# Spreading the next block's score matmuls between the two output projections, and giving the projections separate PSUM banks

## The edit

The six score groups of the next block no longer stand together ahead of the first projection. Three come before it, the fourth between the two projections, the fifth and sixth behind the second one. The four exponentials are spread in the same way, so that the third follows the first norm's ScalarE steps and the fourth the second norm's. The first projection keeps banks 7 and 6; the second one takes banks 4 and 5. VectorE's statistics of the first half now wait for that half alone. The second projection's spill to DRAM is issued by ScalarE behind the fourth exponential.

```diff
--- before.py
+++ after.py
@@ -374,28 +374,6 @@
             wait("sync", "sT", ctx_T)
             load_q(qt + 2)
 
-        if qt + 1 < NQ:
-            nqcols = QB + ((qt + 1) % 2) * 2048
-            wait("tensor", "q%d" % ((qt + 1) % 2), qload[qt + 1])
-            cs = [0] * max(NHS, 2)
-            ce = [0] * NHE
-            wait("tensor", "sC", exp_v[NKT - 2])
-            cs[0] = scores_mms(0, nqcols)
-            wait("tensor", "sC", exp_v[NKT - 1])
-            cs[1] = scores_mms(1, nqcols)
-            for kk in range(NHE):
-                wait("scalar", "sT", cs[kk])
-                wait("scalar", "sT", kt_T[NKT - 4 + kk])
-                ce[kk] = c_op("activation",
-                              A[:, EB + (kk % 4) * 256: EB + (kk % 4 + 1) * 256],
-                              pb[kk % 2][:, 0:256], AF.Exp, inc=True,
-                              scale=1.0 / 32.0, bias=SM[:, 0:1])
-                if kk + 2 < NHS:
-                    wait("tensor", "sC", ce[kk])
-                    cs[kk + 2] = scores_mms(kk + 2, nqcols)
-            carry_exp = tuple(ce)
-            carry_sc = tuple(cs)
-
         wait("vector", "sT", ctx_T)
         v_op("drain")
         v_op("reciprocal", FP[:, 0:256], pb[6][:, 0:256])
@@ -412,16 +390,43 @@
             bank_free[2 + i] = ("sV", relv)
         bank_free[6] = ("sV", relv)
 
-        wait("tensor", "wo", wout_done)
-        wait("tensor", "sV", relv)
-        for sub in range(2):
+        do_hoist = qt + 1 < NQ
+        if do_hoist:
+            nqcols = QB + ((qt + 1) % 2) * 2048
+            cs = [0] * max(NHS, 2)
+            ce = [0] * NHE
+
+            def mk_ce(kk):
+                wait("scalar", "sT", cs[kk])
+                wait("scalar", "sT", kt_T[NKT - 4 + kk])
+                return c_op("activation",
+                            A[:, EB + (kk % 4) * 256: EB + (kk % 4 + 1) * 256],
+                            pb[kk % 2][:, 0:256], AF.Exp, inc=True,
+                            scale=1.0 / 32.0, bias=SM[:, 0:1])
+
+            wait("tensor", "q%d" % ((qt + 1) % 2), qload[qt + 1])
+            wait("tensor", "sC", exp_v[NKT - 2])
+            cs[0] = scores_mms(0, nqcols)
+            wait("tensor", "sC", exp_v[NKT - 1])
+            cs[1] = scores_mms(1, nqcols)
+            ce[0] = mk_ce(0)
+            if NHS > 2:
+                wait("tensor", "sC", ce[0])
+                cs[2] = scores_mms(2, nqcols)
+            if NHE > 1:
+                ce[1] = mk_ce(1)
+
+        def do_outproj(sub, bk0, bk1, defer_spill=False):
             tt = qt * 2 + sub
             slot = tt % 2
             xchan = "xr%d" % slot
             wait("tensor", xchan, xrl_t[slot])
             wait("tensor", "sV", boutb_v)
-            opv = 0
-            for half, pbi in ((0, 7), (1, 6)):
+            if sub == 0:
+                wait("tensor", "wo", wout_done)
+                wait("tensor", "sV", relv)
+            opvh = [0, 0]
+            for half, pbi in ((0, bk0), (1, bk1)):
                 sem, val = bank_free[pbi]
                 wait("tensor", sem, val)
                 for c in range(NCH):
@@ -433,14 +438,16 @@
                 t_mm(pb[pbi][:], IDT[:],
                      A[:, 15360 + slot * 1024 + half * 512: 15360 + slot * 1024 + (half + 1) * 512],
                      False, False)
-                opv = t_mm(pb[pbi][:], ONE_T[0:1, :],
-                           BOUTB[0:1, half * 512:(half + 1) * 512],
-                           False, True, inc=True)
+                opvh[half] = t_mm(pb[pbi][:], ONE_T[0:1, :],
+                                  BOUTB[0:1, half * 512:(half + 1) * 512],
+                                  False, True, inc=True)
+            opv = opvh[1]
             xres_free[slot] = opv
+            wait("vector", "sT", opvh[0])
+            v_op("drain")
+            v_op("bn_stats", BN[:, 0:6], pb[bk0][:])
             wait("vector", "sT", opv)
-            v_op("drain")
-            v_op("bn_stats", BN[:, 0:6], pb[7][:])
-            bnv0 = v_op("bn_stats", BN[:, 6:12], pb[6][:], inc=True)
+            v_op("bn_stats", BN[:, 6:12], pb[bk1][:])
             v_op("drain")
             bnv = v_op("bn_aggr", BN[:, 12:14], BN[:, 0:12], inc=True)
             wait("scalar", "sV", bnv)
@@ -451,17 +458,43 @@
                        inc=True, scale=-0.5)
             wait("vector", "sC", crv)
             v_op("tensor_scalar", A[:, 15360 + slot * 1024: 15360 + slot * 1024 + 512],
-                 pb[7][:], BN[:, 12:13], BN[:, 14:15],
+                 pb[bk0][:], BN[:, 12:13], BN[:, 14:15],
                  ALU.subtract, ALU.mult)
             hv = v_op("tensor_scalar", A[:, 15360 + slot * 1024 + 512: 15360 + (slot + 1) * 1024],
-                      pb[6][:], BN[:, 12:13], BN[:, 14:15],
+                      pb[bk1][:], BN[:, 12:13], BN[:, 14:15],
                       ALU.subtract, ALU.mult, inc=True)
-            bank_free[7] = ("sV", hv)
-            bank_free[6] = ("sV", hv)
-            wait("scalar", "sV", hv)
-            h_spill[slot] = dma("scalar", "h%d" % slot,
-                                hsp_d[tt * 128:(tt + 1) * 128, :],
-                                A[:, 15360 + slot * 1024: 15360 + (slot + 1) * 1024])
+            bank_free[bk0] = ("sV", hv)
+            bank_free[bk1] = ("sV", hv)
+            if not defer_spill:
+                wait("scalar", "sV", hv)
+                h_spill[slot] = dma("scalar", "h%d" % slot,
+                                    hsp_d[tt * 128:(tt + 1) * 128, :],
+                                    A[:, 15360 + slot * 1024: 15360 + (slot + 1) * 1024])
+            return hv, tt, slot
+
+        do_outproj(0, 7, 6)
+        if do_hoist:
+            if NHS > 3:
+                wait("tensor", "sC", ce[1])
+                cs[3] = scores_mms(3, nqcols)
+            if NHE > 2:
+                ce[2] = mk_ce(2)
+        hv1, tt1, slot1 = do_outproj(1, 4, 5, defer_spill=True)
+        if do_hoist:
+            if NHS > 4:
+                wait("tensor", "sC", ce[2])
+                cs[4] = scores_mms(4, nqcols)
+            if NHE > 3:
+                ce[3] = mk_ce(3)
+            if NHS > 5:
+                wait("tensor", "sC", ce[3])
+                cs[5] = scores_mms(5, nqcols)
+            carry_exp = tuple(ce)
+            carry_sc = tuple(cs)
+        wait("scalar", "sV", hv1)
+        h_spill[slot1] = dma("scalar", "h%d" % slot1,
+                             hsp_d[tt1 * 128:(tt1 + 1) * 128, :],
+                             A[:, 15360 + slot1 * 1024: 15360 + (slot1 + 1) * 1024])
 
         while (ha_next + 1) * QC <= (qt + 1) * 256:
             qh = ha_next
```

## The program it belongs to

```python
qkv = x @ W_qkv + b_qkv
q, k, v = jnp.split(qkv, 3, axis=-1)
scores = jnp.einsum('bqd,bkd->bqk', q, k) * inv_sqrt_d
attn = jax.nn.softmax(scores, axis=-1)
ctx = jnp.einsum('bqk,bkd->bqd', attn, v)
...
x = _layernorm(x + (ctx @ W_out + b_out), axis=-1)
```

## Baseline

| what | before |
|---|---|
| time, median of 3 runs | 2562.06 us (2560.51 to 2573.25) |
| time of the profiled execution | 2550.52 us |
| span of its slowest core | 2548.9 us |
| PE busy | 1997.5 us (78%) |
| DVE busy | 514.5 us (20%) |
| ACT busy | 558.3 us (22%) |
| PE's share of the chain that ended last | 64% |
| attention stage, 560 to 1730 us: PE busy, granted clock | 1042.76 of 1170 us, 0.94 |

### Its profile

The page is one execution under the profiler, slowest core; times in us unless marked ns, Lnnn a source line. Parts: engine busy times, 40 slices in busy tenths (PEclk is TensorE's granted clock), DMA queues, the critical chain, the costliest instruction groups (busy, mean ns, idle before and its releaser), DMA issues.

```text
span 2548.9 us, 35729 instructions; the slowest of 8 cores (2538.7 to 2548.9 us)
## 1 busy us (share of the span) xinstructions
PE 1997.5 (78%) x13216; PEld 1325.1 (52%) x13216; DVE 514.5 (20%) x840; ACT 558.3 (22%) x1121; POOL 257.8 (10%) x441
## 2 busy tenths in 40 slices
PE   0598899988988899888988899888267776776565
PEld 0243344666866677666866677666143424342222
DVE  0010010011001110111001110111232424342655
ACT  0112223111211122111211122111053434332000
POOL 0000000000000000000000000000033324242442
PEclk9998899999989999999999999999655656555876
DMA  9534422200001000010000100000649788787997
GB/s 140 83 52 81 66 43 50 59 26 22 14 18 38 26 12 15 26 38 17 18 18 26 33 19 13 26 17 6 125 124 173 180 173 184 180 174 180 307 311 245
DMA packets 225669, 213.82 MB, mean 84 GB/s; under 512 B 147104, under 2 KB 171680, under 8 KB 225184
## 3 DMA queue, kind: packets, MB, share of 16 engines
q0 software_dynamic: 98384, 109.21, 22.5%
q10 hardware_dynamic: 36864, 67.13, 7.4%
q1 hardware_dynamic: 90256, 35.20, 6.4%
HBM read 161.28 MB, written 75.50 MB: 93 GB/s over the span
## 4 chain that ended last, share of the span: by engine, by line
PE 64%; DMA 19%; DVE 6%; SPq 4%; issue 3%; DVEq 1%; ACT 1%; POOL 1%; ACTq 0%; POOLq 0%
PE pb L125 56%; PE pb L122 8%; DMA intersp<-arenaB 8%; DMA arenaC<-hsp 8%; SPq L111 4%; DVE arenaB L132 2%; DMA qsp<-qstage 2%; DVE arenaA L132 1%; DVEq L134 1%; DVE arenaA L134 1%; DVE bnbuf L134 1%; DMA xbf<-x 1%; POOL arenaB L111 1%; DVE arenaC L134 1%; ACT bnbuf L134 0%
## 5 line engine op out<-in xcount | busy, mean ns | idle before, releaser
L125 PE MATMUL pb<-arenaA 128*128 128x512 bf16 x1856 | 480.0, 403 | 192.2 <-DMA arenaA<-xbf 93.0
L125 PE MATMUL pb<-arenaA,arenaC 128*128 128x256 bf16 x4120 | 562.5, 282 | 77.9 <-DVE arenaA L132 77.9
L125 PE MATMUL pb<-arenaA,arenaB 128*128 128x256 bf16 (+1 forms) x4032 | 575.5, 287 | 13.0 <-DMA arenaA<-qsp 6.3
L125 PEld LDWEIGHTS pb<-arenaA,arenaC 128*128 128x128 bf16 x4120 | 414.2, 101 | 144.4 <-issue 84.6
L125 PEld LDWEIGHTS pb<-arenaA,arenaB 128*128 128x128 bf16 (+1 forms) x4032 | 412.0, 105 | 116.0 <-issue 58.4
L132 ACT ACTIVATE arenaA<-pb,smalls 128x256 bf16<-128x256 f32 x512 | 242.8, 474 | 776.8 <-PE pb L122 776.8
L125 PEld LDWEIGHTS pb<-arenaA 128*128 128x128 bf16 x1856 | 184.1, 102 | 435.9 <-issue 249.5
L125 PE MATMUL pb<-arenaB 128*128 128x512 bf16 (+1 forms) x384 | 165.7, 524 | 147.9 <-DMA arenaC<-hsp 75.0
L134 DVE RECIPROCAL arenaF<-pb 128x256 f32<-128x256 f32 x16 | 28.1, 1758 | 921.9 <-PE pb L122 921.9
L125 PEld LDWEIGHTS pb<-arenaB 128*128 128x128 bf16 (+1 forms) x384 | 41.4, 113 | 264.2 <-issue 253.1
L122 PE MATMUL pb<-arenaA,arenaB 128*128 128x256 bf16 (+1 forms) x576 | 165.2, 287 | 0.0
(11 more groups left out here) (54 smaller groups left out, 1116.7 us busy)
## 6 DMA issues: line engine op xcount, KB each, us to landing
arenaC<-hsp POOLq DMA_DIRECT2D x160, 256.0 KB, 3.6
intersp<-arenaB ACTq DMA_DIRECT2D x128, 256.0 KB, 3.4
arenaB<-intersp POOLq DMA_DIRECT2D x128, 256.0 KB, 8.2
arenaB<-f POOLq DMA_DIRECT2D x128, 128.0 KB, 5.0
y<-arenaF ACTq DMA_DIRECT2D x32, 512.0 KB, 8.6
xbf<-x POOLq DMA_DIRECT2D x4, 2048.0 KB, 22.9
qsp<-qstage ACTq DMA_DIRECT2D x64, 128.0 KB, 2.1
arenaA<-qsp SPq DMA_DIRECT2D x16, 512.0 KB, 3.9
```

The costliest lines, as they stand in the source:

```text
L125: e.matmul(o, l, r, start=st, stop=sp))
```

## On the chip

Change in run time: -4.4%.

| | before | after |
|---|---|---|
| time, median of 10 runs each | 2560.86 us | 2449.07 us |
| ratio of the undisturbed runs, 95% interval | 1 | 0.956 (0.9543 to 0.9577) |
| one block of the attention stage, mean of 8 cores | 81.95 us | 74.99 us |
| the last block's end, mean of 8 cores | 22.58 us | 16.85 us |

A forecast was written before the change was run, and what follows sets the result against it. The prediction took TensorE to set the time, with waits for VectorE at block ends and low clock behind them. Fifteen blocks give 105 us and the last about 6: 2562 - 111 = 2451 us, range 2430 to 2482.

The forecast's parts named there:

- The middle wait: Between a block's two projections: TensorE's 4.19 us wait goes, as banks 4 and 5 are free.
- Three gaps instead of two: At a block's end: about 2.3 us idle for the division, some 1.7 for an exponential, 0.6 before the next block.
- What the clock gives back: At the next block's start low clock costs about 1.5 us; short waits give back about half the possible clock saving.
- The sum: Attention stage: 7 us for each of fifteen blocks, 105 us, about 6 for the last, 111 us in all.
- Slower in the end?: Block end: three short gaps hold the clock at half through 14.7 us of work, about 2650 us, chance 0.02.

## Review

### Why the prediction was right

Predicted were 2451 us (2430 to 2482) with 0.96 for faster; measured were 2449.07 us. The main cause of the gain is that the second projection no longer writes the banks that the first one's layer norm still reads. With that alone put into the old kernel the time fell to 2454.87 us, a ratio of 0.9565 (0.9545 to 0.9586), against 0.956 (0.9543 to 0.9577) for the whole change.

- **The middle wait.** The prediction said that the second projection would follow the first with no wait and at full clock, since banks 4 and 5 are free. So it was: in the old kernel TensorE waited 4.19 us there and took 7.2 us for a projection at a clock of 0.64; with the banks changed alone, both projections took 9.6 us together at 1.00. This gave 81.95 - 75.24 = 6.7 us a block.
- **Three gaps instead of two.** The prediction had three waits of TensorE a block: 2.3 us for the division ahead of the first projection, 1.7 for the exponential that stands behind the norm's steps on ScalarE, and 0.6 before the next block. The changed kernel shows 2.52 (2.31 on most cores), 1.32 and 0.51 us. The sum is 4.4 us where the old kernel waited 9.1 us a block.
- **What the clock gives back.** The old kernel ran at low clock twice a block and lost 2.4 us in the second projection and about 1.5 at the start of the next block. The prediction's schedule kept the first projection at full clock (4.8 us) and the low clock at the start of the next block; it then guessed that short waits would give back about half of what the clock could save. The amount was about right: 2.4 us a block come from the clock (6.96 less the 4.6 of shorter waits), of 3.9 that could have been had. The place was wrong. In 107 of 120 blocks the low clock, worth 1.6 us, now comes behind the wait for the division, in the first projection (6.2 us in the block read), and the next block starts at full clock.
- **The sum.** The prediction took 7 us for each of 15 blocks and 6 for the last; measured were 6.96 and 5.7. The 7 doesn't follow from its own terms: half of 3.9 on top of 4.4 of shorter waits would be 6.4, and half of 1.5 on top of the 6.8 of its schedule would be 7.5. That it came within 0.04 us is partly luck, as no row read before the result showed how often a short wait is followed by low clock.
- **Slower in the end?** The prediction's way to 2650 us was that three short gaps hold the clock at half through both projections. In the changed kernel the low stretch ended after about 3.5 us of work, and the second projection ran at 1.00. With the score groups spread but both projections on the same banks, 36 of 120 blocks did have three low stretches, at about 1.6 us each; that kernel was still faster than the old one.

What the prediction didn't say is how little the other half of the change brings, the spreading of the next block's score groups (8 matmuls each). With them spread but both projections on banks 7 and 6 the kernel took 2527.06 us, a ratio of 0.9853 (0.9826 to 0.988), 2.3 us a block. On top of the separate banks, which alone gave a block of 75.24 us, the spreading and what comes with it (the statistics by halves, the late spill) bring 75.24 - 74.99 = 0.25 us a block, which the timed runs don't resolve: the intervals of the ratios overlap. The trade is seen in the waits. Moving three of six groups behind the first projection cuts the wait at the block's end from 4.5 to 1.8 us, but opens one of 2.5 us ahead of the first projection, because the three that are left there (2.6 us) are shorter than the 4.9 us in which VectorE divides, and the low stretch only changes its place. With a fourth group put back ahead of the first projection the kernel took 2419.23 us, a ratio of 0.9426 (0.9396 to 0.9456): that wait fell to 1.65 us, and low clock came in 27 of 120 blocks.

The Trainium skill, in "PSUM — Partial Sum Buffer", section "Summary: rules for kernel authors", says that a kernel that reads PSUM while a matmul runs should target a different bank. The run with the banks alone changed shows what that is worth here: 6.7 us a block.

Still open is how much of the 0.25 us is the statistics by halves: no kernel with that alone was run.

### What to carry to other kernels

When an engine works through a chain (projection, norm, projection, norm) with one set of output banks, give the second link a set of its own before moving work into the gap: the free set was there, as the context banks are empty once the division is done. Work that is used as a filler is worth what the wait it leaves behind doesn't take back, so measure the other engine's job at every place where the filler could stand (4.9 us of division ahead of the first projection here, a norm at the block's end), and try splits between them. Covering the first job whole wasn't best: with separate banks a block took 75.24 us with all six score groups ahead of the first projection, which hides the division and leaves 4.5 us of wait at the end, 73.06 with four and 74.99 with three. The kernel with six also lacked the statistics by halves and the late spill, and five weren't tried. Price a wait of TensorE with the slow stretch that may follow it too, 1.5 to 2.4 us here.

### What the runs showed of the hardware

The granted clock fell behind waits much shorter than the 4 us ones of the old kernel, and what followed didn't go by their length alone. On core 4 of the changed kernel two blocks had the same wait of 2.31 us; behind the first the 8 matmuls took 1.89 us, behind the second 2.69 us:

```profile
600.39 1.89 PE L125 MATMUL pb<-arenaA 128*128 128x512 bf16 x8 [2.31 <-DVE arenaA L132]
```

```profile
673.92 2.69 PE L125 MATMUL pb<-arenaA 128*128 128x512 bf16 x8 [2.31 <-DVE arenaA L132]
```

In the same way waits of 1.32 and 0.51 us were followed by a clock of 0.52 (nearly all of it at the lower level, 1.2 of 2.4 GHz) in some blocks of the kernel with four groups first, and not in others. The Trainium skill, in "TensorE: Matmul & The Clock Gate", section "HAM oscillation — how this bites in real kernels", describes waits for DMA that make the clock fall again and again in one loop; the trace agrees in kind, though the waits here are for VectorE and ScalarE, with one such fall in 107 of the 120 blocks of the changed kernel. The exceptions fall alike on several cores: the fourteenth full block on cores 0, 2 and 5, the second on cores 3, 4 and 7. What decides it between equal waits wasn't tried.
